# Marks one lookup further ahead in the first pair of batch tiles, and lookup 6 of the next pair moved ahead of the late rows

## The edit

VectorE makes mark (0, 2) ahead of the first low part, and so each later mark of the first pair ahead of the low part that it followed. The first pair's buffers are shifted by two (`hot_of`), so that marks (1, 0), (1, 1) and (1, 2) wait for lookups 4, 5 and 6 of the first pair. The samples' numbers for marks are loaded one further ahead of the tables. In `SECOND`, lookup 6 moves ahead of turn 3 and lookup 7 ahead of turn 4; ScalarE's list follows it, with its cuts at the same positions (`SECOND[0:6]`, then the split of table 7, `SECOND[6:10]`, the split of table 8, `SECOND[10:]`).

```diff
 SECOND = [("look", 0), ("turn", 0), ("look", 1), ("turn", 1), ("look", 2), ("turn", 2), ("look", 3), ("look", 4),
-          ("look", 5), ("turn", 3), ("look", 6), ("turn", 4), ("look", 7), ("look", 8)]
+          ("look", 5), ("look", 6), ("turn", 3), ("look", 7), ("turn", 4), ("look", 8)]
...
+NEAR_EXTRA = [x for x in SECOND if SECOND_BANK[x] == EXTRA_BANK][-1]
...
+        def hot_of(pair, k):
+
+            return hot[(k + len(EXTRA)) % HOTS if is_pair(pair, 0) else k % HOTS]
...
             sp.dma_start(idx[:, 0, :], ids[:, 0, :]).then_inc(first_ids_loaded, 16)
+            load_picks(0, 0)
+            load_picks(0, 1)
             for k in range(NP - len(EXTRA)):
-                load_picks(0, k)
                 load_table(k)
+                if k + 2 < NP - len(EXTRA):
+                    load_picks(0, k + 2)
...
                 dve.wait_ge(picks_loaded[k], 16 * pair + (0 if k in EXTRA else 16))
-                if not fresh or k >= HOTS:
+                if is_pair(pair, 1) and k < HOTS:
+
+                    dve.wait_ge(looked_up, NP - len(EXTRA) + (k + 1 - HOTS))
+                elif not fresh or k >= HOTS:
 
                     dve.wait_ge(looked_up, NP * pair + (k + 1 - HOTS))
                 ch = CHS[k]
                 nc.vector.tensor_tensor(
-                    hot[k % HOTS][:, 0:ch, :], ids_here[k][0:KR, :].unsqueeze(1).broadcast_to([KR, ch, 2 * P]),
+                    hot_of(pair, k)[:, 0:ch, :], ids_here[k][0:KR, :].unsqueeze(1).broadcast_to([KR, ch, 2 * P]),
...
             mark(0, 0, True)
             mark(0, 1, True)
+            mark(0, 2, True)
             split_table(0)
-            mark(0, 2, True)
+            mark(0, 3, True)
             split_table(1)
-            mark(0, 3, True)
+            mark(0, 4, True)
             split_table(2)
-            mark(0, 4, True)
+            mark(0, 5, True)
             split_table(3)
-            mark(0, 5, True)
+            mark(0, 6, True)
             split_table(4)
-            mark(0, 6, True)
             split_table(5)
             mark(1, 0, False)
             split_table(6)
...
-            pe.wait_ge(*moved(0, (1, "turn", NG - 1)))
+            pe.wait_ge(*moved(0, (1, *NEAR_EXTRA)))
             turn_extra(1)
```

More of the change, by code:

```diff
@@ L102 @@
 EXTRA_BANK = len(PASSAGE) % TBANKS
-assert EXTRA_BANK == SECOND_BANK["turn", NG - 1] and all(SECOND_BANK["look", k] == BANK[1, "look", k] for k in (7, 8))
+NEAR_EXTRA = [x for x in SECOND if SECOND_BANK[x] == EXTRA_BANK][-1]
+assert SECOND_BANK["look", NP - 1] == BANK[1, "look", NP - 1]
 GRAM_BANKS = 2
@@ L638, in look @@
                     pe.wait_ge(raw_loaded[k], 32)
-                    parts = [(raw[k][:, c, :], hot[k % HOTS][:, c, :].bitcast(F32)) for c in range(CHS[k])]
+                    parts = [(raw[k][:, c, :], hot_of(pair, k)[:, c, :].bitcast(F32)) for c in range(CHS[k])]
                 else:
@@ L643, in look @@
                         pe.wait_ge(low_ready, SPLIT_ORDER.index(k) + 1)
-                    parts = [(part[:, c, :], hot[k % HOTS][:, c, :]) for part in (high[k], low[k])
+                    parts = [(part[:, c, :], hot_of(pair, k)[:, c, :]) for part in (high[k], low[k])
                              for c in range(CHS[k])]
```

## The program it belongs to

```python
e = jnp.stack([tbl_0[ids[:, 0]], ..., tbl_25[ids[:, 25]]], axis=1)      # 2048 x 26 x 128
sd = jnp.einsum('bfd,bd->bf', e, dense)
ss = jnp.einsum('bfd,bgd->bfg', e, e)
pairs = ss[:, iu, ju]                                                   # above the diagonal
h = jnp.concatenate([dense, sd, pairs, dense], axis=1)                  # 607 wide
h = jnp.maximum(h @ W_top1 + b_top1, 0.0)
h = jnp.maximum(h @ W_top2 + b_top2, 0.0)
y = h @ W_top3
```

## Where the time went without the edit

| | before |
|---|---|
| time, median of 3 runs | 377.24 us (375.95 to 378.05) |
| profiled execution | 375.77 us, span 374.0 us |
| PE busy | 345.2 us (92%) |
| DVE busy | 232.8 us (62%) |
| ACT busy | 153.7 us (41%) |
| POOL busy | 262.1 us (70%) |
| chain that ended last | PE 82%, DVE 9%, issue 5%, ACT 2%, DMA 1% |

### Profiler output for the unedited kernel

One profiled execution on the slowest core, in us unless ns is written; L12 is line 12 of the kernel. 1 busy time (PEld: TensorE's weight loads), 2 busy tenths in 40 slices (PEclk: granted clock), 3 DMA queues, 4 the chain that ended last, 5 costly groups with the idle time before them and its releaser, 6 DMA issues.

```text
span 374.0 us, 14838 instructions
## 1 busy us (share of the span) xinstructions
PE 345.2 (92%) x6476; PEld 322.1 (86%) x6476; DVE 232.8 (62%) x134; ACT 153.7 (41%) x393; POOL 262.1 (70%) x284
## 2 busy tenths in 40 slices
PE   1877997899999999999999999999999999999977
PEld 1766897789998899989998899988999899988875
DVE  4796998187925788087861879247980878612330
ACT  1688272236324443245322363244431554223723
POOL 6777777777777777777777777777777777777100
PEclk9999999999999999999999999999999999999999
DMA  6993479222322233223231323222232212121000
GB/s 164 261 230 83 121 190 253 60 76 75 76 68 63 71 77 70 64 61 80 70 78 49 77 65 81 65 62 71 71 74 61 61 56 56 49 56 53 24 4 2
DMA packets 23798, 31.10 MB, mean 83 GB/s; under 512 B 6706, under 2 KB 17858, under 8 KB 23772
## 3 DMA queue, kind: packets, MB, share of 16 engines
q0 software_dynamic: 8832, 18.11, 18.9%
q1 hardware_dynamic: 14908, 12.62, 13.6%
q10 hardware_dynamic: 32, 0.01, 0.0%
HBM read 30.70 MB, written 0.01 MB: 82 GB/s over the span
## 4 chain that ended last, share of the span: by engine, by line
PE 82%; DVE 9%; issue 5%; ACT 2%; DMA 1%; SPq 0%; ACTq 0%; DVEq 0%
PE psT L647 34%; PE psG L696 13%; PE psM L728 12%; PE psT L666 8%; PE psM L741 7%; DVE hot L547 6%; PE psM L719 3%; DVE low L562 2%; PE psM L749 2%; DMA raw<-tbl 1%; PE psM L709 1%; ACT emb L412 0%; PE psT L728 0%; DVE gram L573 0%; ACT h L452 0%
## 5 line engine op out<-in xcount | busy, mean ns | idle before, releaser
L341 POOL DMA_INDIRECT rows<-tbl,idx x272 | 257.4, 946 | 83.8 <-issue 80.8
L547 DVE TENSOR_TENSOR hot<-ids_here,psR 125x2048 fp32r<-125x2048 int16 (+1 forms) x70 | 169.4, 2451 | 17.0 <-PE psT L647 12.4
L573 DVE STREAM_TRANSPOSE gram<-psG 128x864 f32<-128x864 f32 (+1 forms) x32 | 43.4, 1441 | 110.6 <-PE psG L696 110.6
L647 PE MATMUL psT<-hot,high 125*128 125x256 f32 x596 | 86.8, 289 | 6.6 <-DVE low L562 4.6
L647 PEld LDWEIGHTS psT<-hot,high 125*128 125x128 f32 x596 | 75.7, 189 | 9.7 <-issue 4.9
L647 PE MATMUL psT<-hot,low 125*128 125x256 f32 x596 | 82.7, 282 | 0.0
L647 PEld LDWEIGHTS psT<-hot,low 125*128 125x128 f32 x596 | 76.1, 188 | 0.0
L402 ACT COPY emb<-psT 128x128 f32<-128x128 f32 x70 | 28.5, 407 | 97.2 <-PE psT L647 91.9
L696 PE MATMUL psG<-emb 128*27 128x27 f32 x4096 | 54.7, 193 | 7.9 <-issue 3.1
L696 PEld LDWEIGHTS psG<-emb 128*27 128x27 f32 x4096 | 45.0, 104 | 18.4 <-issue 13.2
L412 ACT COPY emb<-psT 128x512 f32<-128x512 f32 (+1 forms) x80 | 43.6, 557 | 18.2 <-PE psT L666 18.2
(11 more groups left out here) (38 smaller groups left out, 124.4 us busy)
## 6 DMA issues: line engine op xcount, KB each, us to landing
ids_here<-picks SPq DMA_DIRECT2D x70, 64.0 KB, 3.0
rows<-tbl,idx POOLq DMA_INDIRECT x272, 3.1
raw<-tbl SPq DMA_DIRECT2D x6, 448.0 KB
raw<-tbl SPq DMA_DIRECT2D x3, 560.0 KB
rows<-dense SPq DMA_DIRECT2D x16, 64.0 KB
w1p<-w_pairs SPq DMA_DIRECT2D x1, 702.0 KB
gram<-w_dense SPq DMA_DIRECT2D x1, 512.0 KB, 10.2
w2s<-w SPq DMA_DIRECT2D x1, 512.0 KB
```

Source lines behind the costliest of these rows:

```text
L341: pool.indirect_dma_start(out=rows[q][:, s, :], out_offset=None, in_=tables[f], in_offset=bass.IndirectOffsetOnAxis(ap=idx[:, tile, f:f + ...
L547: nc.vector.tensor_tensor(hot[k % HOTS][:, 0:ch, :], ids_here[k][0:KR, :].unsqueeze(1).broadcast_to([KR, ch, 2 * P]), psR[0:KR, row_at[ch] ...
L573: nc.vector.transpose(dst, src).then_inc(gram_turned, 1)
L647: last = nc.tensor.matmul(bank[:, 0:2, :], part, one, start=(m == 0), stop=(m == len(parts) - 1))
```

## Timing with the edit

Run time went up by 0.57%.

The changed kernel takes 378.61 us in the median of 20 runs (376.85 to 379.99), the kernel before 376.17 us in the 20 runs beside it: ratio 1.0057, 95% interval 1.0039 to 1.0075. It is slower by about 2.1 us as the ratio has it, by 2.4 us between the medians. The profiled execution took 376.85 us, span 375.0 us.

What follows compares the result with a forecast made beforehand. The prediction took three engines in turn to set the time, VectorE first, then marks and lookups handing over buffers, with TensorE busy to the end. 377.24 us plus 1.6 us of VectorE waiting gave 378.8 us, range 377.0 to 380.4.

Steps and rivals of the forecast that it cites:

- the wait: VectorE ahead of the low part of table 8: start near 57.95 instead of 56.37 us, a wait of 1.6 us.
- the sum: Whole kernel: 377.24 us before plus 1.6 us of VectorE waiting gives 378.8 us, 0.4% longer.
- a cut by position in ScalarE's list: ScalarE: split of table 8 now follows lookup 6's eviction instead of late row group 3's, at 54.12 to 56.33 us, 2.2 us later.
- The start: First part: shifted buffers remove waits of 2.88 and 0.83 us; lookup 6 0.5 us later, next pair's lookup 0 0.3 us earlier.
- a shift there stays to the end: Behind the stage ended by VectorE's last low parts and marks, TensorE is busy to the end, so a shift stays.

## Looking back

### Why the prediction was right

The forecast was 378.8 us, 0.4% longer, against a measured 378.61 us and 0.57%. The direction, the place and about the size of the wait were right. That the two times lie only 0.2 us apart is in part luck: the sum started from 377.24 us, the median of 3 runs of the kernel before, where 20 runs gave 376.17 us, and it added 1.6 us where 2.1 us were lost (2.4 us between the medians). The base was 1.1 us too high, the loss 0.5 to 0.8 us too low.

- **The cause was the one named: a cut by position in ScalarE's list.** The order of lookups was changed for TensorE, and ScalarE's list is cut at the tenth entry, so the split of table 8 fell behind the eviction of lookup 6. In the changed kernel's trace VectorE then waits 1.76 us for it, and the last mark, the transposes of the products and the features follow on VectorE: it is done with the features at 65.96 us, and TensorE starts their transposes at 66.01 us. With that split alone put back ahead of the eviction, the kernel took 376.17 us beside 376.29 us for the kernel before, ratio 1.001 (0.999 to 1.003); with the new order alone on the kernel before it took 379.08 us, ratio 1.007; with the marks alone 376.08 us, ratio 0.9995. The loss lies in this one place.
- **The wait was sized from rows, nearly right.** Forecast: low part of table 8 at 57.95 us, 1.6 us later. Measured: 57.75 us, 1.38 us later, and the transposes of the features 1.41 us later (66.01 against 64.60 us).
- **The start came out as summed.** The forecast had lookup 6 of the first pair 0.5 us later and lookup 0 of the next pair 0.3 us earlier; the traces show 0.47 us later and 0.40 us earlier. The removed waits of 2.88 us (VectorE) and 0.83 us (TensorE) were worth only that, because the split of table 6 on ScalarE became the limit in their place (VectorE waits 2.28 us for it).
- **That a shift there stays to the end shows in medians only.** The forecast took TensorE to be busy behind the features. In single executions that does not hold to a microsecond. With the marks alone the features began 1.04 us earlier than before, and that execution's span was 375.6 us against 374.0. A second profiled execution of the changed kernel began them 1.31 us later than before, at 65.91 us, and its span was 373.9 us. All three had a mean clock of 1.0. TensorE's pauses behind 64 us for which the profile shows no releaser add up to 5.2 us in the kernel before, and to 7.1 and 3.4 us in the other two, which is part of the difference.
- **What the sum lacked: the idle time often slows TensorE behind it.** While the split is late, TensorE stands still 3.20 us ahead of the last lookup. In the profile of the kernel with the new order alone, the granted clock fell to 0.50, that is to 1.2 GHz, behind 3.23 us of idle, and that lookup took 3.97 us instead of 2.47, of which about 1.2 us delayed the features. In the changed kernel's profile the clock stayed at 1.00, but the mean clock was below 0.998 in 23 of its 32 executions in two series. With three long multiplications in the idle time it was so in 1 of 12, though the late split stayed. In the 20 runs the executions below 0.998 took 378.9 us on average and the others 377.5 us. The lower clock is not the whole loss: of the executions at 0.998 or more on one chip, those of the changed kernel took 377.0 us (3 of 12) and those of the kernel before 375.5 us (13 of 21), so that by an estimate from few executions 1.5 us are lost without it. The Trainium skill's page "TensorE: Matmul & The Clock Gate" says in "HAM oscillation — how this bites in real kernels" that a long enough wait for data between groups of matmuls lets the clock drop, so that the next group starts slow. The execution with the new order alone agrees, with its 0.50; that of the changed kernel does not show it, with 1.00 after nearly the same idle.
- **Why undoing the cut brought no gain over the kernel before.** The kernel with the split put back had a clock below 0.998 in 1 of 12 executions, the kernel before in 18 of the 45 that the ratios rest on. At 0.998 or more it took 376.2 us and the kernel before on that chip 375.2 us. So, by these averages, about 1 us is lost somewhere at full clock, and about as much saved by the steadier clock; where the first lies no trace settled, and which idle time of the kernel before lowers its clock stays open too, since its profile is at 1.00.

### What to carry to other kernels

When the order of one engine's work changes, look at every list on another engine that is cut by position: what stood between two cuts is now other work, and a transfer or split that feeds a later stage may wait for it. Put such work by name, behind what it needs. And a wait in front of TensorE can cost more than its length where the clock falls: look at the granted clock behind the longest idle in the stretches, in more executions than the one profiled. A gain or loss of a microsecond inside the kernel is judged by the medians, not by the end of one profiled execution.

### What the runs showed of the hardware

The granted clock after about 3.2 us of idle was not the same in each execution: 1.00 in the changed kernel's profile, 0.50 with the new order alone. It also fell to 0.50 behind pauses of 1.53 and 2.52 us in the kernel with 28 added transposes, while it stayed at 1.00 behind a pause of 1.55 us in the profile of the kernel before. The kernel with those 28 transposes, which filled idle time, was 1.5% slower than the kernel before, and its profile has pauses of up to 2.52 us in TensorE's issue for which it shows no releaser; what brings them is open.
